# Moving rounding, gating and scaling between VectorE, ScalarE and GpSimd, with new orders on every queue, in a fused cross-attention and FP4 feed-forward kernel

## What was changed

Two weight units (5 and 13) are rounded by GpSimd: ScalarE copies the squares with an offset out of PSUM (`w_center`), and GpSimd adds and takes away the steps in place of VectorE. Tiles 0, 1 and 2 of every inner unit are gated by ScalarE and GpSimd, where tiles 0 and 1 were; VectorE gates tile 3 alone. VectorE scales inner unit 3 alone, where it scaled 1 and 3; GpSimd has the other. The orders of nearly all calls, loads, banks and slots are new. No function is changed; the constants and the lists of calls are. Cut to its core:

```diff
-SCALED_BY_DVE = frozenset((('h', 1), ('h', 3)))
-ROUND_BY_POOL = frozenset(())
+SCALED_BY_DVE = frozenset((('h', 3),))
+ROUND_BY_POOL = frozenset((5, 13))
 PLACED = frozenset(range(UNITS))
 LOW_BY_POOL = frozenset(())
-GATED_BY_POOL = frozenset(((0, 0), (0, 1), (1, 0), (1, 1), (2, 0), (2, 1), (3, 0), (3, 1), (4, 0), (4, 1), (5, 0), (5, 1)))
+GATED_BY_POOL = frozenset(((0, 0), (0, 1), (0, 2), (1, 0), (1, 1), (1, 2), (2, 0), (2, 1), (2, 2), (3, 0), (3, 1), (3, 2), (4, 0), (4, 1), (4, 2), (5, 0), (5, 1), (5, 2)))
...
-    "gated": ((0, 2), (0, 3), (1, 3), (1, 2), (5, 3), (3, 3), (2, 2), (2, 3), (3, 2), (4, 2), (4, 3), (5, 2)),
-    "gated_by_pool": ((0, 0), (2, 0), (1, 0), (2, 1), (1, 1), (5, 1), (5, 0), (0, 1), (4, 0), (4, 1), (3, 1), (3, 0)),
+        (1, 0), (5, 0), (0, 0), (2, 0), (4, 0), (2, 1), (1, 1), (4, 1), (0, 1), (0, 2), (1, 2), (0, 3), (1, 3),
+        (2, 3), (3, 1), (2, 2), (3, 2), (3, 0), (3, 3), (5, 1), (4, 3), (4, 2), (5, 3), (5, 2)),
+    "gated": ((0, 3), (1, 3), (2, 3), (3, 3), (4, 3), (5, 3)),
+    "gated_by_pool": (
+        (1, 0), (5, 0), (0, 0), (4, 0), (2, 0), (2, 1), (4, 1), (1, 1), (0, 1), (0, 2), (1, 2), (3, 1), (2, 2),
+        (3, 2), (3, 0), (4, 2), (5, 1), (5, 2)),
     "h_bound": (0, 1, 2, 3, 4, 5),
...
             load_u(4)
             load_x(0)
-            load_wq()
-            load_u(6)
-            load_u(1)
-            load_u(9)
-            load_u(0)
-            load_wv()
-            load_bv()
+            load_x(1)
             load_ctx()
             load_u(2)
-            load_x(1)
+            load_u(0)
+            load_u(6)
+            load_u(3)
+            load_wv()
+            load_u(1)
+            load_wq()
+            load_u(5)
             load_wk()
+            load_bv()
+            load_u(9)
+            load_u(10)
+            load_u(7)
+            load_u(8)
+            load_wo()
             load_bo()
-            load_u(7)
-            load_wo()
-            load_u(10)
-            load_u(3)
-            load_u(8)
-            load_u(5)
+            w_turn(3)
             w_turn(0)
-            w_turn(3)
-            w_turn(5)
+            w_turn(1)
+            w_turn(10)
             w_turn(4)
             w_turn(9)
+            w_turn(2)
+            y_turn(0)
...
             identity()
+            x_root(0)
+            w_over_scale(4)
+            x_root(1)
+            w_over_scale(2)
             constants()
-            w_over_scale(4)
-            x_root(0)
             w_over_scale(6)
+            w_over_scale(5)
             w_over_scale(0)
+            w_over_scale(1)
+            w_over_scale(10)
+            w_round_by_pool(5)
             w_over_scale(9)
-            w_over_scale(1)
-            x_root(1)
-            add_bias(1)
-            add_bias(0)
-            add_bias(3)
-            add_bias(2)
-            w_over_scale(2)
             w_over_scale(7)
             w_over_scale(3)
-            w_over_scale(10)
+            add_bias(3)
             w_tables(0)
-            w_over_scale(5)
+            add_bias(0)
+            add_bias(2)
             w_over_scale(8)
+            add_bias(1)
             w_tables(1)
             y_root(0)
+            w_rounded_by_pool(5)
...
             warm()
+            turn_x(3)
+            turn_x(1)
             turn_x(0)
-            turn_x(1)
+            product_v()
+            turn_largest(0)
+            turn_x(2)
+            spread_largest(0)
             queries(0, 1)
+            product_k()
             queries(0, 0)
-            product_v()
-            product_k()
-            turn_x(3)
-            turn_x(2)
+            spread_v()
+            queries(1, 1)
+            scores(0, 2)
+            scores(0, 0)
+            scores(0, 1)
             queries(1, 0)
-            queries(1, 1)
-            spread_v()
-            turn_largest(0)
-            spread_largest(0)
-            scores(0, 0)
-            scores(0, 2)
-            scores(0, 1)
-            scores(1, 0)
             turn_probs(0, 0, 0)
+            turn_probs(0, 1, 0)
...
+            down(0, 2)
+            down(0, 1)
             down(0, 3)
-            down(0, 1)
             down(0, 0)
+            down(1, 1)
+            down(1, 2)
+            down(1, 0)
             down(1, 3)
-            down(1, 0)
-            down(1, 1)
-            down(0, 2)
-            gate_up(5, 2)
-            down(1, 2)
             down(2, 0)
             down(2, 3)
+            down(2, 2)
             down(2, 1)
-            down(2, 2)
+            down(3, 1)
             down(3, 3)
             down(3, 2)
-            down(3, 1)
             down(3, 0)
+            down(4, 0)
             down(4, 2)
             down(4, 3)
             down(5, 2)
+            down(5, 0)
+            down(4, 1)
             down(5, 3)
-            down(4, 0)
-            down(4, 1)
-            down(5, 0)
             down(5, 1)
```

More of the change, by code:

```diff
@@ L191 @@
-    "w_squares": (4, 6, 0, 9, 1, 7, 2, 10, 5, 3, 8, 16, 15, 14, 13, 11, 12),
+        (0, 0, 0), (0, 1, 0), (0, 1, 1), (0, 0, 1), (1, 1, 1), (1, 0, 0), (1, 1, 0), (1, 0, 1), (2, 1, 1),
+        (2, 1, 0), (2, 0, 1), (2, 0, 0), (3, 1, 1), (3, 0, 1), (3, 0, 0), (3, 1, 0)),
+    "turn_x": (3, 1, 0, 2),
+    "ups": (
+        (5, 0), (1, 0), (0, 0), (2, 0), (4, 0), (2, 1), (4, 1), (1, 1), (0, 1), (0, 2), (1, 2), (3, 1), (2, 2),
+        (3, 2), (3, 0), (5, 1), (4, 2), (5, 2)),
+    "w_bound": (4, 2, 0, 6, 1, 5, 3, 10, 9, 8, 7, 16, 15, 14, 12, 11, 13),
@@ new lines @@
+    "w_center": (5, 13),
+    "w_factors": (0, 1, 2),
+    "w_high": (3, 1, 0, 10, 4, 9, 2, 5, 8, 7, 6, 11, 12, 13, 14, 15, 16),
+    "w_inverse": (4, 2, 6, 0, 1, 5, 10, 9, 7, 3, 8, 16, 15, 14, 12, 13, 11),
+    "w_low": (3, 1, 0, 10, 4, 9, 2, 5, 8, 7, 6, 11, 12, 13, 14, 15, 16),
+    "w_maxima": (4, 2, 0, 3, 6, 1, 5, 9, 10, 8, 7, 16, 15, 14, 12, 13, 11),
+    "w_over_scale": (4, 2, 6, 5, 0, 1, 10, 9, 7, 3, 8, 16, 15, 14, 12, 13, 11),
+    "w_place": (3, 1, 0, 10, 4, 9, 2, 5, 8, 7, 6, 11, 12, 13, 14, 15, 16),
@@ L192 @@
+    "w_round": (4, 2, 6, 0, 10, 9, 7, 1, 3, 8, 15, 14, 12, 11, 16),
+    "w_round_by_pool": (5, 13),
+    "w_rounded": (4, 2, 6, 0, 10, 9, 7, 1, 3, 8, 15, 14, 12, 11, 16),
+    "w_rounded_by_pool": (5, 13),
+    "w_squares": (4, 2, 6, 5, 0, 10, 9, 7, 1, 3, 8, 15, 14, 12, 13, 11, 16),
     "w_tables": (0, 1, 2),
-    "w_turn": (0, 3, 5, 4, 9, 7, 1, 2, 10, 8, 6, 12, 11, 13, 14, 15, 16),
-    "weigh_values": ((0, 0), (0, 1), (1, 1), (1, 0), (2, 1), (2, 0), (3, 1), (3, 0)),
+    "w_turn": (3, 0, 1, 10, 4, 9, 2, 5, 8, 7, 6, 11, 13, 12, 14, 15, 16),
@@ L704, in _ @@
             y_turn(3)
+            w_turn(11)
+            w_turn(13)
+            h_turn(0)
             w_turn(12)
-            h_turn(0)
-            w_turn(11)
             h_turn(1)
-            w_turn(13)
             h_turn(2)
@@ L853, in _ @@
             y_low(1)
+            y_root(3)
+            gated_by_pool(1, 0)
+            gated_by_pool(5, 0)
             y_over_scale(2)
-            y_root(3)
+            w_over_scale(16)
             gated_by_pool(0, 0)
-            w_over_scale(16)
+            w_over_scale(15)
+            y_over_scale(3)
+            gated_by_pool(4, 0)
+            gated_by_pool(2, 0)
             y_times_scale(2)
-            gated_by_pool(2, 0)
-            gated_by_pool(1, 0)
             y_low(2)
-            y_over_scale(3)
             gated_by_pool(2, 1)
-            w_over_scale(15)
+            y_times_scale(3)
+            w_over_scale(14)
+            gated_by_pool(4, 1)
+            y_low(3)
             gated_by_pool(1, 1)
-            gated_by_pool(5, 1)
-            y_times_scale(3)
-            gated_by_pool(5, 0)
-            w_over_scale(14)
-            gated_by_pool(0, 1)
-            y_low(3)
-            w_over_scale(13)
-            gated_by_pool(4, 0)
-            w_over_scale(11)
-            gated_by_pool(4, 1)
-            w_over_scale(12)
-            h_over_scale(0)
-            w_tables(2)
-            h_over_scale(1)
-            h_times_scale(0)
-            h_low(0)
-            gated_by_pool(3, 1)
-            h_over_scale(2)
-            gated_by_pool(3, 0)
-            h_low(1)
-            h_over_scale(3)
-            h_times_scale(2)
+            w_over_scale(12)
+            gated_by_pool(0, 1)
+            gated_by_pool(0, 2)
+            w_over_scale(13)
+            w_over_scale(11)
+            w_round_by_pool(13)
+            h_over_scale(0)
+            gated_by_pool(1, 2)
+            w_tables(2)
+            gated_by_pool(3, 1)
+            h_times_scale(0)
+            gated_by_pool(2, 2)
+            w_rounded_by_pool(13)
+            h_over_scale(1)
+            gated_by_pool(3, 2)
+            gated_by_pool(3, 0)
+            h_over_scale(2)
+            h_low(0)
+            h_times_scale(1)
+            h_over_scale(3)
+            h_low(1)
+            h_times_scale(2)
+            gated_by_pool(4, 2)
+            gated_by_pool(5, 1)
             h_low(2)
```

(416 more changed lines are left out.)

319 lines of the change are left out of this document (70 added, 249 removed), and 45 rows, old and new, of tables (FILL_ORDER, HALF_ORDER, SILU_ORDER, SQUARE_ORDER).

## The program it belongs to

```python
def reference(x, ctx, w_q, b_q, w_k, b_k, w_v, b_v, w_o, b_o, w_gate, w_up, w_down):
    def fp4_linear(x, w):                       # both operands go through fp4
        return einsum('bsk,nk->bsn', fp4(x), fp4(w))
    n = layernorm(x)
    q, k, v = heads(n @ w_q.T + b_q), heads(ctx @ w_k.T + b_k), heads(ctx @ w_v.T + b_v)
    x = x + (softmax(q @ k.T / sqrt(32)) @ v) @ w_o.T + b_o
    y = layernorm(x)
    h = silu(fp4_linear(y, w_gate)) * fp4_linear(y, w_up)
    return x + fp4_linear(h, w_down)
```

## The kernel as it stood

| | |
|---|---|
| time, median of 3 runs | 201.32 us (200.38 to 202.84) |
| the profiled execution: its time | 200.36 us |
| its span, slowest core | 198.6 us |
| spans of the eight cores | 190.5 to 198.6 us |
| TensorE busy | 171.1 us (86%) |
| VectorE busy | 154.1 us (78%) |
| ScalarE busy | 119.4 us (60%) |
| GpSimd busy | 105.2 us (53%) |
| mean granted TensorE clock, slowest core | 0.922 |

### One profiled run, no edit

How to read it: one execution, slowest core, us unless ns; L and a number is a source line. 1 busy time by engine, 2 the same in 40 slices (tenths; PEclk the granted TensorE clock), 3 DMA queues, 4 the chain that set the end, 5 groups by cost and what they waited for, 6 DMA issues and landing times. The chain is left out here.

```text
span 198.6 us, 2781 instructions; the slowest of 8 cores (190.5 to 198.6 us)
## 1 busy us (share of the span) xinstructions
PE 171.1 (86%) x809; PEld 104.8 (53%) x809; DVE 154.1 (78%) x243; ACT 119.4 (60%) x303; POOL 105.2 (53%) x91
## 2 busy tenths in 40 slices
PE   6515996989919969898989999999999999999691
PEld 6513773978807755776634455434544444543240
DVE  0358959489998887999999886999999799494023
ACT  0353545155688998797649986775876856443100
POOL 6052391691376344103545597973397987848200
PEclk9955599589985978999999999999999999999999
DMA  4899799980000005199799749930005597699722
GB/s 108 182 307 347 247 332 193 295 301 29 2 0 0 3 0 106 30 213 211 88 205 181 189 109 276 299 60 0 3 0 105 95 197 132 110 203 182 144 109 107
DMA packets 54584, 28.30 MB, mean 143 GB/s; under 512 B 50779, under 2 KB 50907, under 8 KB 54056
## 3 DMA queue, kind: packets, MB, share of 16 engines
q1 hardware_dynamic: 54280, 28.11, 59.9%
q10 hardware_dynamic: 288, 0.00, 0.1%
HBM read 14.48 MB, written 1.05 MB: 78 GB/s over the span
## 5 line engine op out<-in xcount | busy, mean ns | idle before, releaser
L1034 PE MATMUL tp<-gu,xT 128*128 128x512 f16 (+1 forms) x288 | 58.1, 361 | 0.3 <-DMA xT<-half 0.2
L326 POOL TENSOR_TENSOR w_raw<-w_raw,w_words 128x1024 f32<-128x1024 f32 (+1 forms) x17 | 31.9, 1882 | 29.9 <-DVE w_words L321 29.8
L1034 PEld LDWEIGHTS tp<-gu,xT 128*128 128x128 f16 x288 | 27.8, 98 | 30.0 <-DMA xT<-half 1.0
L296 DVE TENSOR_REDUCE w_amax<-w_raw 128x64 f32<-128x1024 f32 (+1 forms) x17 | 19.8, 1174 | 13.9 <-DMA w_raw<-in_ffn_w 13.9
L332 ACT ACTIVATE sq<-w_raw 128x1024 f32<-128x1024 f32 (+1 forms) x23 | 22.7, 989 | 12.7 <-DVE w_raw L343 5.3
L337 DVE SCALAR_TENSOR_TENSOR w_raw<-sq,w_raw 128x1024 f32<-128x1024 f32 (+1 forms) x23 | 26.8, 1167 | 3.0 <-ACT sq L332 2.9
L343 DVE SCALAR_TENSOR_TENSOR w_raw<-sq,w_raw 128x1024 f16<-128x1024 f32 (+3 forms) x21 | 24.2, 1152 | 0.1
L1049 PE MATMUL sc<-dnT,gu 128*128 128x512 f16 x99 | 22.7, 379 | 1.6 <-DMA gu<-half 1.6
L952 PE MATMUL tp<-xT,gu 128*128 128x256 f32 x64 | 17.2, 435 | 3.1 <-ACT xT L1180 3.1
L952 PEld LDWEIGHTS tp<-xT,gu 128*128 128x128 f32 x64 | 14.0, 222 | 6.3 <-issue 3.9
L989 PE MATMUL sc<-kbd,qT 128*128 128x308 f32 (+1 forms) x40 | 13.5, 471 | 4.2 <-ACT probs L1218 4.2
(11 more groups left out here) (117 smaller groups left out, 291.8 us busy)
## 6 DMA issues: line engine op xcount, KB each, us to landing
w_raw<-in_ffn_w SPq DMA_DIRECT2D x16, 512.0 KB, 12.8
x_res<-in_x SPq DMA_DIRECT2D x2, 512.0 KB, 13.6
gu<-in_wqT SPq DMA_DIRECT2D x1, 1024.0 KB, 12.5
dnT<-in_wvT SPq DMA_DIRECT2D x1, 1024.0 KB, 14.7
dnT<-in_wkT SPq DMA_DIRECT2D x1, 1024.0 KB, 21.4
wo<-in_woT SPq DMA_DIRECT2D x1, 1024.0 KB, 26.0
out<-x_res SPq DMA_DIRECT2D x4, 256.0 KB, 2.4
gu<-half SPq DMA_TRANSPOSE x17, 4.4
```

What stands on the lines that cost most here:

```text
L296: nc.vector.tensor_reduce(u.amax[n], blocks(u.values[n]), AX.X, ALU.max, apply_absolute_value=True) \
L326: nc.gpsimd.tensor_tensor(blocks(u.values[n]), blocks(u.values[n]), per_block(u.rec[n]), ALU.mult) \
L1034: last = nc.tensor.matmul(bank_of(name)[:, 0:width], yT[:, a, c, t * P:(t + 1) * P], gu[:, units_[0]:units_[-1] + 1, w, :, c * P:(c + 1) * P],
```

## Forecast, written ahead of the run

The prediction took TensorE to bound the kernel. Gains of 2 + 1 + 1 = 4 us at best were halved for late loads to about 2 us, giving 199.0 us, from 194.5 to 204.5.

## Measured

The edit saved 3.9% of the run time.

The kernel takes 195.37 us (193.47 to 197.19) where it took 200.85 us on the same chip: ratio 0.9614, 95% interval 0.9532 to 0.9696. By this ratio it is faster by 3.9%; the forecast was 1.2%. The two medians alone would give 0.973: 0.9614 is what the shortest execution, 193.47 us, gives over 201.23 us, the mean of the four before.

A forecast was written before the change was run, and what follows sets the result against it.

The forecast's parts named there:

- The start: Before the first gate: query products begin near 26 us, not 18.52, yet TensorE passes the exponentials' wait some 2 us earlier.
- The clock: TensorE's granted clock, 0.922 of full speed on average, may gain a little: perhaps 1 us.
- loads that land late: Late loads cost directly, so half of the 4 us sum was taken off, leaving about 2 us.
- From the gates on: Second half: the wait of `down` for turned halves, 1.6 us, shrinks by about 1 us.
- has room: ScalarE was said to have room for two more copies and six more evictions; no cost was given.
- VectorE's relief: VectorE loses 8.8 of 154 us in rounding, gates and scaling, mostly off the path once the gates have begun.
- The rival: GpSimd, given 14 us more, mostly in the second half, delays the last turned halves 5 us: 206 us; slower chance 0.15.

## Looking back

### Why the prediction was wrong in size

**The main cause.** The new orders keep TensorE fed while the attention starts, and so keep its clock at full speed there. The last of four query products now runs behind the first scores, in the time in which ScalarE makes the first exponentials. With this one call put back ahead of the scores the kernel took 0.9994 of the time before (0.9876 to 1.0113), where the whole change gives 0.9614 (0.9532 to 0.9696). From the first scores to the first gate TensorE lost 5.3 us to the half clock before and 0.0 after (mean of eight cores), and idled 7.1 and 3.9 us, although one query product of 3.65 us had come into that stage.

The call is necessary and not enough. Moved to that place in the orders before, it gave nothing: TensorE still waited 3.6 to 5.9 us just ahead of the scores for the largest weights (the largest values of weight units 0 to 3, which VectorE finds and TensorE spreads) and still 2.2 us for the exponentials, only later, and lost 5.5 us of clock in the attention. (That kernel's ratio, 1.0416, 1.0269 to 1.0564, comes from late cores, two of eight in the profiled execution; the other six spanned 191.8 to 197.1 us.) In the new orders the wait for the largest weights is 0.9 us at most. That the loads of these units first, and the early place of the call, are what removes it is read from the traces and was not tried by itself.

**The start: the direction was right, the size was not.** The forecast said that loads in a new order start the query products near 26 us in place of 18.52, and that TensorE is still some 2 us ahead once it is past the wait for the exponentials. On the slowest core the load of the query weights landed at about 27 us and the products began at 27.69. But TensorE was past that wait at 50.9 us on the mean of the cores, where it had been at 56.9: 6.0 us earlier and not 2. The forecast had left out the wait for the largest weights, up to 4.6 us before, and the clock. Of the hole of 4 us behind the first scores a wait of 0.3 us is left.

**The clock: the step that failed.** The forecast gave the granted clock "perhaps 1 us". It took the idle time before the scores of tile 1 as a loss of its own length and put next to nothing on the half clock around it. Before the first gate TensorE lost 13.4 us of clock in the kernel before (8.1 up to the first scores, 5.3 behind them) and 7.2 in the kernel after: 6.3 us less. Its idle time there fell by 3.5 us, from 21.1 to 17.6. In the kernel before, on the core that spans 195.1 us, TensorE came to the scores and past them so:

```profile
51.10 0.58 PE L924 MATMUL tp<-ident,wtop 2*128 2x2 f32 x2 [4.35 <-DVE wtop L1636]
51.62 3.73 PE L989 MATMUL sc<-kbd,qT 128*128 128x308 f32 x10
57.80 1.82 PE L989 MATMUL sc<-kbd,qT 128*128 128x308 f32 x4 [2.46 <-ACT probs L1218]
```

and its clock in these ten microseconds and the next ten was (last three numbers: clock, DMA share, GB/s):

```profile
50.00:60.00 10.00, 6.44 (x19) 4.75 (x19) 9.71 (x15) 8.40 (x29) 7.29 (x6) 0.67 0.00 0
60.00:70.00 10.00, 8.45 (x53) 6.69 (x51) 9.86 (x21) 9.69 (x35) 4.13 (x3) 0.94 0.01 2
```

The 0.67 is two stretches at 0.50, one from 47.6 to 54.4 us, begun in the wait of 4.35 us for the largest weights, and one from 57.9 us on, behind the wait of 2.46 us for the exponentials. The ten score matmuls took 3.73 us, where they take 2.24 in the kernel after. The eight cores of the kernel before show both: on the six that waited 2.3 to 4.6 us for the largest weights the half clock began at 45 to 49 us, ahead of their scores, and on the two that waited 0.37 us it began at 58.5 us, in a wait of 4.05 us for the exponentials.

Half clock is 1.2 GHz of 2.4. With the query product put back in the new orders, waits of 1.39 and 1.13 us were followed by up to 6.8 us at a granted clock of 0.50, and score matmuls of 1.02 us took 1.88. Eight useless matmuls in the same hole took the loss from 2.1 us to 0.2 and shortened the stage from 48.3 to 47.1 us; two groups of seven in the kernel before took its loss from 5.3 us to 2.8, though there the whole kernel became no faster (1.0083, 0.9963 to 1.0202). So here idle time ahead of the stretch is what brings the half clock, and the wait cost more than it showed. The Trainium skill, "TensorE: Matmul & The Clock Gate", section "What's actually happening", puts it so: "the default state is throttled, and activity releases the throttle". The trace agrees.

The forecast had 3 us for all that lies ahead of the first gate, and took half of its whole sum off again for loads that land late. Measured were 9.4 us (first gate at 102.2 and 92.8 us): 1.7 at the start and 7.7 in the attention, where idle time fell by 3.2 and the lost clock by 5.3 us (the two overlap where TensorE idles at half clock).

**From the gates on: the sign was wrong.** The forecast expected 1 us less, from a shorter wait for turned halves. That wait went from 1.6 to 1.2 us on the slowest core, and on the mean of the cores it did not shrink (1.0 and 1.1). The stage from the first gate to the last product grew from 88.5 to 93.6 us: 2.5 us more of idle time, and 2.6 us lost to a granted clock of 0.81, which the profile before did not have at all. The idle time is new waits: TensorE waited 1.4 to 2.7 us on every core for ScalarE's evictions, which got six more and which the forecast had put at nothing ("has room"), and 0.5 to 1.0 us for VectorE's gates; the kernel before had neither. Behind the last product 0.8 us came back.

**VectorE's relief: off the path before, on it after.** The forecast said that most of the 8.8 us taken off VectorE lies off the path. For the old orders nothing speaks against it: there TensorE idled 1.5 us from the first gate to the last product, and the new shares of the gates, put into the old orders, made the kernel slower by 8% in the one execution that can be compared. But the new orders bring TensorE to the gates 9.4 us earlier, and VectorE's rounding and gates have to keep up. With the new orders and the old shares the kernel took 1.0253 (1.0138 to 1.0367) of the time before, and TensorE waited 6.9 us for VectorE's gates on one core. The orders win the time ahead of the gates, and the shares seem to let it be kept; each alone was slower. How much of either loss is due to the places into which I put the moved calls stays open, so the part of the shares is not shown as firmly as that of the orders.

**The rival.** GpSimd, fuller by 15 us (105.2 to 120.0), was to hold the last turned halves up by 5 us. The waits of the `down` products for halves were 1.2 us on the slowest core. This way to a slower time did not come about in these orders.

### What to carry to other kernels

Where the page shows a stretch of low granted clock, look at TensorE's idle time just ahead of it, and price the two together: here one call put back brought 2.2 us of idle time and 2.1 us of lost clock with it. Look too at the wait before that one: in the old orders the same call gave nothing, as TensorE came to it at half clock from another wait. A product that needs nothing new belongs behind the first step of a chain that other engines must answer. And when a stage is sped up, ask which engine was just in time for it: relief that is worth nothing at the old pace may be what keeps the gain.

### What the runs showed of the hardware that was not expected

TensorE's granted clock has a third value, 0.81, and it is not tied to idle time: TensorE was busy 20.00 of 20 us in it. In the profile after, all eight cores had it while the gates ran, for 11.4 to 15.2 us in all from 96 us on, and four of them for 3.3 to 3.5 us at 31 to 33 us. In a run with the query product put back, the four cores of one die held it from 98 us or so to their end, and took 205.9 to 207.2 us where the other die took 188.8 to 197.6; of core 0:

```profile
110.00:130.00 20.00, 20.00 (x78) 8.31 (x77) 15.76 (x22) 14.89 (x36) 16.27 (x17) 0.81 0.85 157
```

The Trainium skill, "TensorE: Matmul & The Clock Gate", section "Seeing it yourself", tells of a peak-current limiter that takes a whole die to 13/16 of its clock once three of its cores run dense matmuls. The value agrees. The extent not always: in the run of the old orders with the new shares, cores 6 and 7 held 0.81 and cores 4 and 5 of the same die did not. Whether a denser attention makes this stretch likelier was not tried.
